# A graph and expert layer on one core: routing in five batches with fixed slot regions per expert, and index columns of the first three edge groups made within the node stage

### What does this kernel compute?

```python
# 3750 nodes of 256 features, 120000 edges sorted by dst, 8 relations, 4 heads, 8 experts of 1024 hidden
def graph(h, conv, attn_l, attn_r, bias, src, dst, typ):
    feat = einsum('ni,rhid->rnhd', h, conv)
    fs, fd = feat[typ, src], feat[typ, dst]
    e = leaky_relu(sum(fs * attn_l[typ], -1) + sum(fd * attn_r[typ], -1), 0.2)
    alpha = segment_softmax(e, dst)
    return segment_sum(alpha[..., None] * fs, dst).reshape(3750, 256) + bias

def experts(xt, Wr, br, ln_g, ln_b, W1, b1, W2, b2):
    top_p, top_idx = top_k(softmax(xt @ Wr + br), 2)
    weights = top_p / top_p.sum(-1, keepdims=True)
    xn = (xt - mean(xt)) * rsqrt(var(xt) + 1e-5)
    y[e] = gelu((xn * ln_g[e] + ln_b[e]) @ W1[e] + b1[e]) @ W2[e] + b2[e]
    return sum_k(weights[k] * y[top_idx[k]])

x = x + graph(layernorm(x), ...)
x = x + experts(layernorm(x), ...)
```

### What was edited?

The node stage now stores one small block of pad rows, makes x plus bias on GpSimd and stores it, loads the records of the first three edge groups during tiles 10 to 21, and makes their columns after tiles 15, 19 and 23. The edge stage starts with the gathers of those groups, and its record loads begin with the fourth. The route stage goes through the 30 tiles in five batches of 6. Each expert has a slot region of fixed size, so a batch's slots are known as soon as the batch is counted, and its rows can be scattered then; ScalarE normalises, and the second norm is computed from the first one's variance. At the end of the stage pad rows are copied behind each expert's last slot, and the first weights are loaded. The expert stage reads the start row of each tile from a table.

```diff
+GBUFS = 3
+AHEAD = 3
...
-SLOTS = SLOT_TILES * SLOT_TILE
+REGION = ROWS + SLOT_TILE
+PAD_ROW = EXPERTS * REGION
+SLOTS = PAD_ROW + SLOT_TILE
...
+def load_records(sp, sb, edges, meta, g, landed, of=range(GB)):
+    edge_rows = edges.rearrange("t h c e -> (t h) (c e)")
+    for b in of:
+        at = sp.value_load(sb["pair_row"][0:1, bass.ds(g, 1), b], min_val=0, max_val=(CHUNK_ROWS - BLK) * HEADS)
+        sp.dma_start(meta[b * BLK * HEADS:(b + 1) * BLK * HEADS], edge_rows[bass.ds(at, BLK * HEADS), :]).then_inc(landed, 16)
...
 def node_stage(...):
...
+        COLUMNS = [PLAN0 + 7 + 4 * g for g in range(AHEAD)]
...
                     if i == 2:
                         sp.wait_ge(pad_ready, 1)
-                        halves = slots_x.rearrange("(k j p) f -> j p k f", p=P, j=SLOT_TILE // P)
-                        for j in range(SLOT_TILE // P):
-                            sp.dma_start(halves[j], pad_row[:, j:j + 1].to_broadcast([P, SLOT_TILES, DW])).then_inc(slots_zero, 16)
+                        sp.dma_start(slots_x[PAD_ROW:PAD_ROW + SLOT_TILE].rearrange("(j p) f -> p j f", p=P),
+                                     pad_row[:]).then_inc(slots_zero, 16)
+                    if i in (4, 8, 12):
+                        b = i // 4 - 1
+                        lo, hi = BATCHES[b]
+                        sp.wait_ge(xb_ready, b + 1)
+                        sp.dma_start(xb_dram.rearrange("(t p) f -> p t f", p=P)[:, lo:hi], xb[:, lo:hi]).then_inc(xb_stored, 16)
+                    if 0 <= i + 5 - COLUMNS[0] < 4 * AHEAD:
+                        g, part = divmod(i + 5 - COLUMNS[0], 4)
...
+                        load_records(sp, sb, edges, meta[:, g % 2], g, meta_in[g], range(part * GB // 4, (part + 1) * GB // 4))
...
+                def columns_of(g):
+                    dve.wait_ge(meta_in[g], 16 * GB)
+                    if g:
+                        dve.wait_ge(rowsT_ready, g)
+                    records_to_rows(dve, sb, meta[:, g % 2], rows, g, rows_ready, g + 1)
+                    step(record_marks(dve, sb, rows, g, g))
+                    scale_marks(dve, sb, g)
+                    dve.wait_ge(rowsT_ready, g + 1)
+                    type_column(dve, sb, psW, g)
+                    index_columns(dve, sb, psW, g)
...
+                    if i in COLUMNS:
+                        g = COLUMNS.index(i)
+                        pe.wait_ge(rows_ready, g + 1)
+                        for k in range(3):
+                            ins = pe.transpose(psW[:, k * P:(k + 1) * P], rows[:, k], ident)
+                        ins.then_inc(rowsT_ready, 1)
...
 def edge_stage(nc, sb, edges, feats):
...
-                load_meta(0)
+                load_records(sp, sb, edges, meta, AHEAD, meta_in)
...
-                    wait_apart(pool, idx_ready, g + 1, carrier)
+                    if not isinstance(g, int) or g >= AHEAD:
+                        wait_apart(pool, idx_ready, g - (AHEAD - 1), carrier)
...
 def route_stage(...):
+        BT = 6
+        NB = TILES // BT
...
+                sp.wait_ge(table_ready, 1)
+                for e in range(E):
+                    at = sp.value_load(pad_at[0:1, e:e + 1], min_val=0, max_val=E * REGION - SLOT_TILE)
+                    sp.dma_start(slots_x[bass.ds(at, SLOT_TILE), :], slots_x[PAD_ROW:PAD_ROW + SLOT_TILE]).then_inc(pads_in, 16)
+                for s in range(2):
+                    load_weights(sp, sb, s, s, experts1, experts2, b2)
+                sp.wait_ge(pads_in, 16 * E)
...
             def _(act):
+                deviation(0)
+                for b in range(NB):
+                    act.wait_ge(norm_ready, b + 1)
+                    for i in range(BT):
+                        n = b * BT + i
+                        normalise(b, i, 0, xt[:, n % 2]).then_inc(xt_ready, 1)
+                        if i >= 1:
+                            turned(n - 1)
+                    turned(b * BT + BT - 1)
+                    if b + 1 < NB:
+                        deviation(b + 1)
+                    for i in range(BT):
+                        for k in range(2):
+                            ins = normalise(b, i, 1, xn[:, b * BT + i, k, 0:D])
+                        ins.then_inc(xn_ready, 1)
+                        if i == 1:
+                            act.wait_ge(second_ready, b + 1)
+                            act.activation(second[:], second[:], ACT.Exp).then_inc(exped, 1)
...
             def _(dve):
+                for b in range(NB):
+                    if b + 1 < NB:
+                        moments(b + 1)
+                    if b + 2 < NB:
+                        step(mean_of_edges(b + 2))
+                    experts_of(b)
+                    if b + 1 < NB:
+                        factors(b + 1)
...
             def _(pool):
-                with pool.Fori(0, TILES // 2) as i:
-                    for q in range(2):
-                        wait_apart(pool, xn_ready, i * 2 + q + 1, carrier)
-                        for k in range(2):
-                            pool.indirect_dma_start(slots_x, bass.IndirectOffsetOnAxis(ap=slot_col[:, q, k:k + 1], axis=0),
-                                                    xn[:, q, k], None).then_inc(scattered[q], 16)
+                for n in range(TILES):
+                    wait_apart(pool, xn_ready, n + 1, carrier)
+                    if n % BT == 0:
+                        wait_apart(pool, slots_ready, n // BT + 1, carrier)
+                    for k in range(2):
+                        pool.indirect_dma_start(slots_x, bass.IndirectOffsetOnAxis(ap=slot_i[:, k, n:n + 1], axis=0),
+                                                xn[:, n, k], None).then_inc(scattered, 16)
+                pool.wait_ge(scattered, 32 * TILES)
...
 def expert_stage(...):
-                    sp.dma_start(xrow[:, q], slots_x[bass.ds(s * SLOT_TILE, SLOT_TILE), :].rearrange(
+                    at = sp.value_load(sb["row_of"][0:1, bass.ds(s, 1)], min_val=0, max_val=PAD_ROW)
+                    sp.dma_start(xrow[:, q], slots_x[bass.ds(at, SLOT_TILE), :].rearrange(
                         "(j p) f -> p j f", p=P)).then_inc(x_in[q], 16)
```

More of the change, by code:

```diff
@@ L65 @@
 SLOT_TILES = (2 * ROWS + EXPERTS * (SLOT_TILE - 1)) // SLOT_TILE
-SLOTS = SLOT_TILES * SLOT_TILE
+REGION = ROWS + SLOT_TILE
+PAD_ROW = EXPERTS * REGION
+SLOTS = PAD_ROW + SLOT_TILE
+assert REGION % SLOT_TILE == 0 and REGION % P == 0
 DW = D + 2
@@ L143, in mean_var, with records_to_rows, record_marks, scale_marks @@
     step(dve.tensor_scalar(mean, mean, 0.5, None, ALU.mult))
-def node_stage(nc, sb, x, conv, conv_t, attn, edges, numbers_dram, feats, slots_x, cst_dram):
+def load_records(sp, sb, edges, meta, g, landed, of=range(GB)):
[3 more added lines that the diff above has]
+        sp.dma_start(meta[b * BLK * HEADS:(b + 1) * BLK * HEADS], edge_rows[bass.ds(at, BLK * HEADS), :]).then_inc(landed, 16)
+def records_to_rows(dve, sb, meta, rows, g, ready, value):
+    dst, src, typ = (meta[:, k * UNIT:(k + 1) * UNIT] for k in range(3))
+    dve.scalar_tensor_tensor(rows[:, 0], src, float(RELS), typ, ALU.mult, ALU.add)
+    dve.tensor_copy(rows[:, 2], typ)
+    dve.tensor_scalar(rows[:, 1], dst, sb["tile_off"][:, bass.ds(g, 1)], None, ALU.add).then_inc(ready, 1)
+    dve.wait_ge(ready, value)
+def record_marks(dve, sb, rows, g, r):
+    cat, reset = sb["cat"], sb["reset"]
+    dve.tensor_scalar(cat[:, r, 2:4], rows[:, 1, 0:UNIT:UNIT - 1], 64.0, sb["tile_of"][:, bass.ds(g, 1)], ALU.mult, ALU.add)
+    dve.tensor_copy(cat[:, r, 4:5], rows[:, 1, 0:1])
+    dve.memset(reset[:, r, 0:UNIT + 1:UNIT], 0.0)
+    return dve.tensor_tensor(reset[:, r, 1:UNIT], rows[:, 1, 1:UNIT], rows[:, 1, 0:UNIT - 1], ALU.not_equal)
+def scale_marks(dve, sb, r):
+    return dve.tensor_scalar(sb["reset"][:, r, 1:UNIT], sb["reset"][:, r, 1:UNIT], -BIG, None, ALU.mult)
+def type_column(dve, sb, ps, r):
+    iota8 = sb["cst"][:, C_IOTA8:C_IOTA8 + RELS]
+    return dve.tensor_tensor(sb["typeT"][:, r], ps[:, 2 * P:3 * P:HEADS].unsqueeze(2).to_broadcast([P, GU, RELS]),
+                             iota8.unsqueeze(1).to_broadcast([P, GU, RELS]), ALU.is_equal)
+def index_columns(dve, sb, ps, r):
+    dve.tensor_copy(sb["idxT"][:, r], ps[:, 0:P:HEADS])
+    return dve.tensor_scalar(sb["ndlT"][:, r], ps[:, P:2 * P:HEADS], -1.0, None, ALU.mult)
+def node_stage(nc, sb, x, conv, conv_t, attn, edges, numbers_dram, feats, slots_x, cst_dram, bias, xb_dram):
     with ExitStack() as ctx:
@@ L185, in node_stage @@
         row = t("row", [1, GROUPS * GB])
+        meta = t("meta_n", [P, 2, 3 * UNIT], I32)
+        rows = t("rows_n", [P, 3, UNIT])
         psF = ctx.enter_context(nc.psum_tensor("psF", [P, BUFS, 2, 512], F32))
@@ L199, in node_stage @@
         row_stored = [sem("row_stored0"), sem("row_stored1")]
+        meta_in = [sem(f"meta_in_n{g}") for g in range(AHEAD)]
+        rows_ready, rowsT_ready = sem("rows_ready_n"), sem("rowsT_ready_n")
+        pairs_ready = sem("pairs_ready")
```

(212 more changed lines are left out.)

210 lines of the change are left out of this document (65 added, 145 removed).

### What did one profiled run look like?

How to read it: one execution, slowest core, us unless ns; L and a number is a source line. 1 busy time by engine, 2 the same in 40 slices (tenths; PEclk the granted TensorE clock), 3 DMA queues, 4 the chain that set the end, 5 groups by cost and what they waited for, 6 DMA issues and landing times. The chain is left out here.

```text
span 2456.1 us, 38962 instructions
## 1 busy us (share of the span) xinstructions
PE 1892.9 (77%) x9120; PEld 1601.1 (65%) x9121; DVE 1177.0 (48%) x3099; ACT 797.2 (32%) x2061; POOL 1217.9 (50%) x1135
## 2 busy tenths in 40 slices
PE   6699646888878878877787877775320899999998
PEld 5588545776666666666666666663320788888887
DVE  2122114767666666756576675767853111112111
ACT  1122144545444444544344453420100222222221
POOL 1000067777777777777777777770036122222222
PEclk9899856878887888878788787887555899999999
DMA  5733234333333343333333333331312566666664
GB/s 192 231 149 145 107 99 109 103 105 104 104 102 103 101 106 102 105 103 104 106 101 105 102 104 103 103 99 34 102 41 89 190 189 190 198 197 183 198 204 118
DMA packets 125257, 308.80 MB, mean 126 GB/s; under 512 B 26423, under 2 KB 77623, under 8 KB 111572
## 3 DMA queue, kind: packets, MB, share of 16 engines
q0 software_dynamic: 61344, 150.28, 23.7%
q1 hardware_dynamic: 63796, 157.32, 18.9%
HBM read 243.96 MB, written 63.54 MB: 125 GB/s over the span
## 5 line engine op out<-in xcount | busy, mean ns | idle before, releaser
L560 POOL DMA_INDIRECT gath<-feats,idxT x996 | 1038.5, 1043 | 610.4 <-DVE ndlT L591 307.2
L870 PE MATMUL psP<-gath,hot 128*128 128x260 f32 x1992 | 600.9, 454 | 27.7 <-DVE gath L682 27.2
L870 PEld LDWEIGHTS psP<-gath,hot 128*128 128x128 f32 x1992 | 426.3, 225 | 108.5 <-DVE gath L682 21.9
L857 PE MATMUL psE<-er,hotT 128*128 x1992 | 318.7, 310 | 117.6 <-issue 112.3
L857 PEld LDWEIGHTS psE<-er,hotT 128*128 128x128 f32 x1992 | 305.9, 234 | 156.8 <-issue 156.2
L796 ACT COPY hotT<-psOT 128x512 f32<-128x512 f32 x249 | 144.9, 582 | 576.1 <-PE psOT L843 575.7
L1280 POOL DMA_INDIRECT out<-yrow,node x74 | 114.4, 1546 | 433.8 <-DVE yrow L1388 419.6
L786 ACT ACTIVATE hot<-cst,ndlT 128x128 f32<-128x128 f32 x996 | 317.6, 393 | 36.3 <-DVE ndlT L591 36.3
L682 DVE TENSOR_TENSOR gath<-gath 128x1024 f32<-128x1024 f32 x249 | 302.3, 1224 | 9.9 <-ACT gath L815 2.3
L691 DVE TENSOR_TENSOR acc<-acc,psP 128x260 f32 x498 | 210.1, 422 | 186.9 <-PE psP L870 77.1
L1307 PE MATMUL psH<-xeT,w1buf 128*128 128x256 f32 x1184 | 263.7, 381 | 0.2 <-DVE xeT L1366 0.2
(11 more groups left out here) (194 smaller groups left out, 1126.3 us busy)
## 6 DMA issues: line engine op xcount, KB each, us to landing
w1buf<-in_experts SPq DMA_DIRECT2D x37, 1030.0 KB, 9.0
w2buf<-in_experts SPq DMA_DIRECT2D x37, 1024.0 KB, 5.1
feats<-frow SPq DMA_DIRECT2D x30, 1040.0 KB, 3.9
gath<-feats,idxT POOLq DMA_INDIRECT x996
slots_x<-pad_row SPq DMA_DIRECT2D x2, 4773.0 KB, 31.3
xrow<-slots_x SPq DMA_DIRECT2D x37, 258.0 KB, 7.1
meta<-in_edges SPq DMA_DIRECT2D x512, 12.0 KB
b_all<-in_b SPq DMA_DIRECT2D x37, 128.0 KB, 6.2
```

The source lines that it names most:

```text
L560: pool.indirect_dma_start(gath[:, r, u], None, feats, bass.IndirectOffsetOnAxis(ap=idxT[:, r, u:u + 1], axis=0)).then_inc(gath_in[r], 16)
L857: ins = pe.matmul(psE[:, u * W // 512, u * W % 512:u * W % 512 + W], hotT[:, j % 2, k * P:(k + 1) * P], tables[k // BLK], start=True, stop ...
L870: ins = pe.matmul(psP[:, bank(g, b, r), 0:FW], hot[:, r, u], gath[:, r, u], start=u % BLK == 0, stop=u % BLK == BLK - 1)
```

### How long did it take before?

| what | value |
|---|---|
| median of three runs | 2456.24 us |
| profiled execution, its span | 2457.89 us, 2456.1 us |
| 60 to 120 us (node stage) | PE busy 37.03 us, DMA share 0.83, granted clock 0.83 |
| 120 to 180 us (node stage) | PE busy 60.00 us, DMA share 0.34, granted clock 1.00 |
| 1720 to 1760 us (route stage) | DVE busy 36.05 us, PE 2.49 us |
| 1760 to 1800 us (route stage) | PE busy 33.36 us, DVE 29.76 us, granted clock 0.50 |
| 1840 to 1880 us (route stage) | POOL busy 26.09 us, DVE 14.30 us |
| logits of the 30 tiles (L1036) | PE 26.0 us, 120 matmuls |
| transposes of the 30 tiles (L1031) | PE 19.8 us, 60 |

### Faster or slower?

The kernel now needs 4.7% less time.

The changed kernel takes 2341.41 us, the median of eight runs (2337.54 to 2346.4), beside 2457.15 us for the kernel before (eight runs, 2454.89 to 2459.82). The ratio is 0.9529, with a 95% interval of 0.9518 to 0.9539. The profiled execution has a span of 2342.7 us, 113.4 us less than before.

What follows compares the result with a forecast made beforehand. The prediction took TensorE, held up by pad stores, to bound the node stage, GpSimd the edge stage, and successive passes then scatters the route stage. 2456 - 16 - 25 - 70 = 2345 us, range 2316 to 2370 us.

Steps and rivals of the forecast that it cites:

- a round that was sized too long: Route stage: five rounds of 19 to 20 us each, 11 us of tiles and 8 us of choosing experts and counting.
- a tail that was sized too short: Route stage: 20 us for the last scatters, pads and weights after the five rounds.
- The forecast's way to end slower: Route stage: short steps, semaphores and table loads do not overlap, 45 us a batch, 260 us in all; about 2477 us.
- Node stage: forecast -16 us: Node stage: -22 us of pad-store waiting and -2 us of clock, against +8 us of TensorE stops for index columns.
- The step that the pad stores held up the feature stores: Node stage: two large pad stores queue ahead of feature rows, so ScalarE and TensorE wait; a small store gives -22 us.
- The -2 us for the clock: Node stage: the clock fell in TensorE's pause behind the pad stores; without the pause, -2 us.
- The three stores of x plus bias: Node stage: these added stores fit between the feature stores.
- The three stops for index columns: Node stage: TensorE stops until VectorE has emptied the tile and converted the records, 2.5 us each, +8 us.
- Edge stage: forecast -25 us: Edge stage: with columns made ahead, the first gather starts at about 289.5 us, not 314.54, moving the whole stage.
- That GpSimd paces this stage: Edge stage: no gather after the first waits for data; idle before the rest is 0.30 us each.
- Route stage: forecast -70 us: Route stage: 198 us of passes then scatters becomes 131 us in batches, -67 us, and early weights give 3 us more.
- Weights loaded early: forecast -3 us of the -70: End of the route stage: loading the first expert weights early gives 3 us beyond the -67 us from batches.

### Why was the prediction right, and which terms were off?

The forecast of 2345 us, in a range of 2316 to 2370 us, met 2341.41 us. The main cause of the gain is the route stage: it became 79 us shorter up to the first matmul of an expert, and the largest part of that is overlap. With the stage put back into one batch, so that no scatter could start before all experts were chosen, the kernel took 2390.7 us, 49.3 us more. By the marks of the profiles it is 45.8 us of the 79.0: the route stage took 205.9 us before, 172.7 us in one batch and 126.9 us in five. The first 33.2 us come from cheaper passes and from rows that stay in SBUF. The median times put the overlap 3.5 us higher than the marks; single runs of one kernel lie up to 9 us apart.

That the sum came within 4 us is partly luck: the node and edge stages gave 6.3 us less than forecast in the profiled executions and the route stage 9 us more, and within the route stage a round that was sized too long and a tail that was sized too short stood against each other. The forecast's way to end slower, 45 us a batch because the short steps and table loads do not overlap, did not come: a batch took 16.1 us.

**Node stage: forecast -16 us, measured -12.5 us.** The step that the pad stores held up the feature stores and through them TensorE was right: with these stores put back the wait was 24.3 us again and the kernel 26.4 us slower. The -2 us for the clock was right too. In the kernel before the granted clock was 0.50 of full speed from 88 to 104 us, when the pause ended, and 24 matmuls behind it took 7.47 us:

```profile
101.93 7.47 PE L408 MATMUL psF<-wext,xT 128*128 128x264 f32 x24 [21.94 <-ACT er L230]
```

In the changed kernel, at a clock of 1.00, 32 of them take 7.29 us, so 24 take 5.5 us, 2.0 us less:

```profile
98.79 7.29 PE L496 MATMUL psF<-wext,xT 128*128 128x264 f32 x32
```

The three stores of x plus bias did fit in: no wait for a row buffer is left. The three stops for index columns were forecast at 8 us; the trace has 4.2 us of waiting and three transposes' stretches of 0.55 us, together 5.9 us, and without the column work the stage ended 5.2 us earlier. The term that was missing is GpSimd: the forecast gave adding the bias there no price, but it held two short operations of VectorE for 6.55 and 6.60 us, in place of 0.17 us each, and ScalarE waited 8.33 us behind them. In the profiled execution TensorE then waited 3.4 us for ScalarE and afterwards worked at a clock of 0.50 for a while, which cost an estimated 2.8 us (24 matmuls took 8.66 us; the same ones took 5.88 us in another execution of this node stage, at 1.00). In that other execution the clock did not fall and the stage was 15.4 us shorter than before, close to the forecast. Without the additions the node stage ended 1.6 us earlier than in that execution and 4.45 us earlier than in the profiled one of the changed kernel.

**Edge stage: forecast -25 us, measured -22.2 us.** That GpSimd paces this stage was read from its idle time, of which nothing but 0.30 us per gather was left after the first. The first gather moved by 25.2 us against the start of the stage, as forecast. The stretch from the first to the last gather was 4.1 us longer in this profile, and the tail behind it 1.1 us shorter. The total busy time of the same 996 gathers was 1037.8 to 1042.3 us in the five profiles of the changed kernel and its variants, and in three of them the stretch was 1340.1 to 1341.4 us beside 1340.7 us before, so the 4 us is the spread of one execution and not an effect. With the columns made late again the kernel took 2357.9 us, 16.5 us more; the first gather started 24.8 us later in its stage, less the 5.2 us of column work that the node stage was spared this makes 19.6 us, and the profiled executions lie 18.1 us apart.

**Route stage: forecast -70 us, 3 us of them for weights loaded early, measured -79 us.** The forecast split the stage, up to the first row load of the expert stage, into 14 us of start, five rounds of 19 to 20 us, and 20 us of tail: 131 us. The trace has 11.9, 78.5 and 30.1 us: 120.5 us. The mis-sized term is the round, which was put at 19 to 20 us. In the timeline of the changed kernel, the rounds of ScalarE begin 16.1 us apart, function table loads included:

```profile
1704.44 1.08 ACT L1091 ACTIVATE xt<-xs,off,scl 128x256 f32<-128x256 f32 x2
...
1711.73 1.28 ACT L1087 ACT_TABLE_LOAD   x1
...
1715.22 1.28 ACT L1115 ACT_TABLE_LOAD   x1
...
1720.55 1.08 ACT L1091 ACTIVATE xt<-xs,off,scl 128x256 f32<-128x256 f32 x2
```

The work of VectorE for the next batch fitted fully under TensorE and ScalarE, and the choosing of experts took 5.6 us from its first operation to the slots, not 8. The tail was too short for a reason that the forecast did not have: GpSimd needs 81 us for the 60 scatters, about as long as the rounds take, so once the first has started the scatters set the pace themselves. The path is 26.9 us to the first scatter, 80.1 us of scatters up to the last one, and 13.5 us to the row load. By this path, faster rounds would give little more, and an earlier first scatter or fewer scatters would; no run tried either.

**Weights loaded early: forecast -3 us of the -70.** From the first row load to the first expert matmul the kernel before took 8.5 us and the changed one 6.4 us, so 2.1 us. But from the last scatter to the row load it went from 8.3 to 13.5 us. In the run with all tiles in one batch the pads and weights had long landed by the last scatter, and the same stretch was 8.7 us; in the changed kernel they moved at that moment, the DMA share was 0.90 to 1.00 from 1780 to 1800 us, and the last scatter took 7.4 us to land beside a median of 2.7 us. That the loads delayed it is likely from this; a run with the loads at another place was not made.

On ScalarE's table loads, the Trainium skill (the page "ScalarE: Activation LUTs", What ACT_TABLE_LOAD costs) gives 1.28 us for a load and a further 1.38 us of draining. The loads here agree, 1.28 us each; the second part does not show: in the round above the activation behind the load starts at 1713.02 us, 0.01 us after it ends, and the load starts 0.02 us after the copy ahead of it.

### What carries over to other kernels?

Where one engine must issue a long row of small transfers, look at how early its first one can start before looking at anything else: fixed regions in place of a global count let the scatters begin after a fifth of the data, and that was worth more than all the cheaper passes. A large store that nobody needs soon still stands ahead of small ones that somebody waits for, so its price is read from the waits of the engines, not from the share of the DMA. Work given to an idle GpSimd is not free while VectorE is on a chain of short steps; here it cost 1.6 to 4.5 us.

### What did the runs show of the hardware that was not expected?

A small operation of VectorE on 128x12 elements took 6.55 us while an addition of GpSimd ran, and 0.17 us when it did not. Not every operation of VectorE was held: twelve statistics operations took 4.01 us in all, three quarters of it beside the first of GpSimd's additions, and the same without them. The Trainium skill (the page "SBUF — State Buffer", Who interferes with whom) says that a VectorE instruction with two SBUF inputs contends with a GpSimd instruction that reads SBUF, and calls their shared ports "an exclusive lock". The trace agrees: the held operations have two inputs in SBUF, the statistics one, GpSimd's larger additions are 6.67 and 6.72 us long, and the two held operations end at 41.35 and 47.99 us, within 0.1 us of the ends of those additions.

Indirect transfers of 128 rows cost GpSimd nearly the same either way: 0.95 us per gather of 260 words a row and 0.97 us per scatter of 258 words a row where nothing slows them, with 0.30 us between two. Over a whole stage of the changed kernel the means are 1.05 us each, so about 1.35 us with the gap is the pace of both the edge and the route stage.
